# Layer 2 of a four-layer MoE kernel: from two pairs of batches to one pipeline over four batches

### What does this kernel compute?

```python
def _L2_cond_ref(x, w, W_base, b_base, As, Bs):          # SCALING = 2.0
    out = jnp.einsum('btc,oc->bto', x, W_base) + b_base
    h = jnp.einsum('btc,erc->bter', x, As)
    lora = jnp.einsum('bter,eor,be->bto', h, Bs, w)
    return out + lora * SCALING

def _L2_ffn_ref(hidden_states, w_router, W1, b1, W2, b2):
    B, S, D = hidden_states.shape
    k = int(S * CAPACITY_FACTOR)                          # 0.5
    scores = jnp.einsum('bsd,d->bs', hidden_states, w_router)
    top_scores, top_idx = jax.lax.top_k(scores, k)
    weights = jax.nn.sigmoid(top_scores)
    selected = jnp.take_along_axis(hidden_states, top_idx[:, :, None], axis=1)
    h = jax.nn.gelu(jnp.einsum('bkd,df->bkf', selected, W1) + b1)
    processed = jnp.einsum('bkf,fd->bkd', h, W2) + b2
    update = weights[:, :, None] * processed
    ...
x = x + _L1_ffn_ref(_L1_cond_ref(x, cond_8, ...), ...)
x = x + _L2_ffn_ref(_L2_cond_ref(x, cond_8, ...), ...)
x = x + _L3_ffn_ref(_L3_cond_ref(x, cond_8, ...), ...)
```

### What does the change do?

Layer 2 loops over four batches. The eight FFN steps of batch b carry the chain of batch b + 1 between them: transposes after step 2, low-rank and base products after step 5, the way back after 6, the scores after 7; ScalarE and VectorE have their parts in the same places. Four chunks of 1280 columns hold the FFN weights and a quarter each of the conditioning weights. They are loaded once, split by ScalarE and VectorE, and stay in the four slots of the ring. GpSimd has only the gathers left in layer 2, all in a row, each batch's slots released by the transposes of two batches ahead. Each token tile's gather has its own semaphore, and so `combine` and the transposes go tile by tile. The functions whose body is not shown (`low_rank_back`, `scores2`, `l2_down`, `weights_of_tokens`, `rank_tokens`, `select_tokens`, `token_weights`, `cond2_residue`) hold the statements of before for one batch.

```diff
-C_L2L, C_L2C, C_L2F, C_L2 = 0, 1, 2, 6
-CHUNKS = C_L1 + TILES1 + PAIRS * C_L2
-WIDTHS = ([1024] * 6 + [1536] * 4 + [1024] * 3) * PAIRS + [1024] * TILES1 + ([512] * 2 + [1024] * 4) * PAIRS
+C_L2, L2_CHUNKS, CW2 = C_L1 + TILES1, 4, 1024 + D
+CHUNKS = C_L2 + L2_CHUNKS
+WIDTHS = ([1024] * 6 + [1536] * 4 + [1024] * 3) * PAIRS + [1024] * TILES1 + [CW2] * L2_CHUNKS
 ACT_SPLIT = [C_PAIR * it + c for it in range(PAIRS) for c in range(C_L0C + 2, C_QKV + 2)] + [
-    *range(C_L1, C_L1 + TILES1)]
...
-            for it in range(PAIRS):
-                if it > 0:
-                    chunk(l2_chunk(it, C_L2L), A["l2l"], 512)
-                chunk(l2_chunk(it, C_L2C), A["l2c"], 512)
-                for c in range(4):
-                    chunk(l2_chunk(it, C_L2F + c), A["l2"][c], 1024)
+            for c in range(2):
+                chunk(C_L2 + c, A["l2"][c], CW2)
+                for j in range(TILES1 - Y_LAG + 3 * c, min(TILES1 - Y_LAG + 3 * c + 3, TILES1)):
+                    store_y(j)
+            for c in range(2, L2_CHUNKS):
+                chunk(C_L2 + c, A["l2"][c], CW2)
 
...
-                split(l2_chunk(0, c))
             for i in range(4):
                 pool.wait_ge(*y_out[i](0, (TILES1 + 3 - i) // 4))
             pool.wait_ge(*idx_tiles(0, 1))
-            for b in range(2):
+            for b in range(BATCH):
+                if b >= 2:
+                    pool.wait_ge(*accT_ready(b - 2, 1))
                 for t in range(NT):
                     for j in range(TOP1):
                         gather(b, t, j)
-            for it in range(PAIRS):
-                for c in range(C_L2):
-                    if it > 0 or c > 1:
-                        split(l2_chunk(it, c))
-                    if it == 0 and c >= 2:
-                        t = c - 2
-                        for u in U:
-                            if t == 0:
-                                pool.wait_ge(*accT_ready(0, 2 * u + 2))
-                            for j in range(TOP1):
-                                gather(2 + u, t, j)
 
...
+            def rows_transposed(b):
+                u = b % 2
+                if b >= 2:
+                    pe.wait_ge(*x2_done(b - 2, 1))
+                for t in range(NT):
+                    pe.wait_ge(*combined(b, t + 1))
+                    for m in range(KD):
+                        mm = nc.tensor.transpose(B(u, 2 + m)[:, tok(t)], grow(u, t, 0)[:, P * m:P * m + P], ident[:])
+                mm.then_inc(accT_ready.sem, 1)
+            def low_rank_and_base(b):
+                u = b % 2
+                pe.wait_ge(*w_ready(0, CHUNKS))
+                pe.wait_ge(*x2_lo(b, 1))
+                for k in range(KD):
+                    mm = mm3(B(u, 2)[:], *part2(0, k), x_hi[u][:, k, :], x_lo[u][:, k, :], k == 0, k == KD - 1)
+                mm.then_inc(hA_ready.sem, 1)
+                for m in range(KD):
                     for k in range(KD):
...
+            def l2_up(b, m):
+                u, (wh, wl) = b % 2, weights2(m // 2)
+                if m >= 2:
+                    pe.wait_ge(*f2_hid(b, m - 1))
+                else:
+                    pe.wait_ge(*l2c_x(b, m + 1))
...
+            def l2_down(b, m):
+                u, (wh, wl) = b % 2, weights2(m // 2)
+                pe.wait_ge(*f2_hid(b, m + 1))
+                if m == 0:
+                    pe.wait_ge(*sc_sb(b, 1))
...
+            rows_transposed(0)
+            low_rank_and_base(0)
+            low_rank_back(0)
+            scores2(0)
+            for b in range(BATCH):
                 for m in range(8):
...
+                    l2_up(b, m)
+                    if m >= 1:
+                        l2_down(b, m - 1)
+                    if b + 1 < BATCH:
+                        if m == 2:
+                            rows_transposed(b + 1)
+                        elif m == 5:
+                            low_rank_and_base(b + 1)
+                        elif m == 6:
+                            low_rank_back(b + 1)
+                        elif m == 7:
+                            scores2(b + 1)
+                weights_of_tokens(b)
+                l2_down(b, 7)
...
+            for c in range(L2_CHUNKS):
+                g = C_L2 + c
+                act.wait_ge(*raw_in[g % 2](0, g // 2 + 1))
+                act.wait_ge(*y1_ready(0, TILES1 - W_SLOTS + c + 1))
+                nc.scalar.activation(w_hi[g % W_SLOTS][:, 0:CW2], raw[g % 2][:, 0:CW2], ACT.Copy
+                                     ).then_inc(w_hi_act.sem, 1)
+            def x2_round(b):
+                act.wait_ge(*x2_added(b, 1))
+                nc.scalar.activation(x_hi[b % 2][:], xT[b][:], ACT.Copy).then_inc(x2_hi.sem, 1)
...
+            for b in range(BATCH):
+                u = b % 2
                 for m in range(8):
...
+                    act.wait_ge(*f2_ready(b, m + 1))
+                    nc.scalar.activation(B(u, m % 2)[:], B(u, m % 2)[:], ACT.Gelu_apprx_tanh,
+                                         bias=vec("b1", m)).then_inc(f2_gelu.sem, 1)
+                    act.wait_ge(*f2_gelu(b, m + 1))
+                    if m >= 4:
+                        act.wait_ge(*f2_down(b, m - 3))
+                    nc.scalar.activation(hid_hi[u][:, m % 4, :], B(u, m % 2)[:], ACT.Copy).then_inc(f2_hi.sem, 1)
+                    if b + 1 < BATCH:
+                        if m == 3:
+                            x2_round(b + 1)
+                        elif m == 5:
+                            low_rank_round(b + 1)
+                        elif m == 6:
+                            cond2_round(b + 1)
+                        elif m == 7:
+                            scores2_out(b + 1)
+                    elif m == 2:
+                        act.wait_ge(*x2_done(1, 1))
+                        for a in range(2):
+                            nc.scalar.activation(x_hi[a][:], xT[a][:], ACT.Copy).then_inc(x3_hi.sem, 1)
+                    elif m >= 6:
                         act.wait_ge(*raw_in[m - 6](0, CHUNKS // 2 + 1))
...
+                        act.wait_ge(*f2_down(b, 2 * (m - 6) + 2))
                         nc.scalar.activation(w_hi[m - 6][:], raw[m - 6][:], ACT.Copy).then_inc(d3_hi.sem, 1)
...
+                    if m == 5:
+                        act.wait_ge(*sel_ready(b, 1))
+                        nc.scalar.activation(st[u][:, 6, :], st[u][:, 3, :], ACT.Exp,
+                                             scale=-1.0).then_inc(sig_exp.sem, 1)
+                act.wait_ge(*wbc_ready(b, 1))
+                nc.scalar.activation(G[u][:, T:2 * T], B(u, 0)[:], ACT.Copy).then_inc(wbc_sb.sem, 1)
...
+            for c in range(L2_CHUNKS):
+                g = C_L2 + c
+                dve.wait_ge(*w_hi_act(0, ACT_SPLIT.index(g) + 1))
+                v.tensor_tensor(w_lo[g % W_SLOTS][:, 0:CW2], raw[g % 2][:, 0:CW2],
+                                w_hi[g % W_SLOTS][:, 0:CW2].bitcast(F32), ALU.subtract).then_inc(w_ready.sem, 1)
+            v.tensor_scalar(cond_er[:], cond_er[:], SCALING2, None, ALU.mult).then_inc(er_scaled.sem, 1)
+            dve.wait_ge(*er_scaled(0, 1))
+            def combine(b, t):
                 u = b % 2
...
+            def add_experts(b):
+                dve.wait_ge(*accT_ready(b, 1))
+                for m in range(KD):
+                    ins = v.tensor_tensor(xT[b][:, m, :], xT[b][:, m, :], B(b % 2, 2 + m)[:], ALU.add)
+                    if m < KD - 1:
+                        step(ins)
+                ins.then_inc(x2_added.sem, 1)
+                dve.wait_ge(*x2_added(b, 1))
+            def x2_residue(b):
+                dve.wait_ge(*x2_hi(b, 1))
+                v.tensor_tensor(x_lo[b % 2][:], xT[b][:], x_hi[b % 2][:].bitcast(F32),
+                                ALU.subtract).then_inc(x2_lo.sem, 1)
...
+            def add_ffn(b):
+                u = b % 2
+                dve.wait_ge(*f2_down(b, 8))
...
+            for t in range(NT):
+                combine(1, t)
+            for b in range(BATCH):
+                u = b % 2
                 for m in range(8):
...
+                    dve.wait_ge(*f2_hi(b, m + 1))
+                    v.tensor_tensor(hid_lo[u][:, m % 4, :], B(u, m % 2)[:], hid_hi[u][:, m % 4, :].bitcast(F32),
+                                    ALU.subtract).then_inc(f2_hid.sem, 1)
+                    if m == 0 and b > 0:
+                        add_ffn(b - 1)
+                    if m == 3 and b + 1 < BATCH:
+                        add_experts(b + 1)
+                    if m < NT:
+                        rank_tokens(b, m)
+                    if m == 4:
+                        if b + 1 < BATCH:
+                            x2_residue(b + 1)
+                        select_tokens(b)
+                    if m == 5:
+                        if b + 2 < BATCH:
+                            combine(b + 2, 0)
+                            combine(b + 2, 1)
+                        if b + 1 < BATCH:
+                            low_rank_residue(b + 1)
```

(185 more changed lines are left out.)

130 lines of the change are left out of this document (16 added, 114 removed).

### What did one profiled run look like?

The page is one execution under the profiler, slowest core; times in us unless marked ns, Lnnn a source line. Parts: engine busy times, 40 slices in busy tenths (PEclk is TensorE's granted clock), DMA queues, the critical chain, the costliest instruction groups (busy, mean ns, idle before and its releaser), DMA issues.

```text
span 1652.4 us, 18474 instructions
## 1 busy us (share of the span) xinstructions
PE 1330.1 (80%) x6484; PEld 1118.2 (68%) x6484; DVE 1064.1 (64%) x1881; ACT 550.7 (33%) x871; POOL 721.3 (44%) x342
## 2 busy tenths in 40 slices
PE   5999889998984888449598888987889889966628
PEld 4898676897764777437477777766677677755416
DVE  7598666598662544257664323589569955995984
ACT  2302213202213676304244435434443344322001
POOL 3320114520035555566123433477547644763552
PEclk9898988797977999869899999999999999977858
DMA  5300002300036888523111322221222222100001
GB/s 168 138 27 13 26 26 80 99 26 1 1 105 219 232 248 238 168 82 96 35 47 43 117 77 77 77 77 58 70 71 83 70 71 71 64 13 26 26 25 38
DMA packets 53099, 133.45 MB, mean 81 GB/s; under 512 B 6528, under 2 KB 30096, under 8 KB 52880
## 3 DMA queue, kind: packets, MB, share of 16 engines
q1 hardware_dynamic: 45168, 114.58, 22.1%
q0 software_dynamic: 4608, 12.59, 2.4%
q10 hardware_dynamic: 3232, 5.11, 0.9%
HBM read 109.97 MB, written 22.28 MB: 80 GB/s over the span
## 4 chain that ended last, share of the span: by engine, by line
PE 42%; DVE 22%; POOL 13%; issue 10%; ACT 6%; DMA 6%; SPq 0%; ACTq 0%; DVEq 0%; POOLq 0%
PE bank L357 13%; PE bank L361 12%; PE bank L360 12%; DMA raw<-in_l1e 5%; POOL w_lo L549 4%; DVE G L379 3%; POOL VW L379 3%; DVE bank L1856 2%; ACT w_hi L1252 2%; DVE acc L1880 2%; POOL w_lo L496 2%; POOL xs L504 2%; DVE F L1880 1%; PE bank L679 1%; POOL w_last L496 1%
## 5 line engine op out<-in xcount | busy, mean ns | idle before, releaser
L549 POOL TENSOR_TENSOR w_lo<-raw,w_hi 128x1536 fp32r<-128x1536 f32 x48 | 168.8, 3517 | 282.7 <-ACT w_hi L1252 260.7
L357 PE MATMUL bank<-x_hi,w_hi 128*128 128x512 f32 (+1 forms) x560 | 224.5, 401 | 78.1 <-POOL w_lo L549 37.7
L360 PE MATMUL bank<-x_lo,w_hi 128*128 128x512 f32 (+1 forms) x560 | 216.5, 387 | 0.0
L361 PE MATMUL bank<-x_hi,w_lo 128*128 128x512 f32 (+1 forms) x560 | 216.0, 386 | 0.0
L357 PEld LDWEIGHTS bank<-x_hi,w_hi 128*128 128x128 f32 x560 | 112.4, 201 | 110.8 <-POOL w_lo L549 48.1
L496 POOL TENSOR_TENSOR w_lo<-raw,w_hi 128x1024 fp32r<-128x1024 f32 (+2 forms) x57 | 140.0, 2456 | 83.4 <-ACT w_hi L1099 81.6
L357 PE MATMUL bank<-hid_hi,w_hi 128*128 128x512 f32 x328 | 133.2, 406 | 20.1 <-DVE hid_lo L1705 9.1
L493 POOL CAST w_hi<-raw 128x1024 fp32r<-128x1024 f32 (+2 forms) x21 | 22.7, 1079 | 262.3 <-issue 206.7
L360 PE MATMUL bank<-hid_lo,w_hi 128*128 128x512 f32 x328 | 131.1, 400 | 0.0
L361 PE MATMUL bank<-hid_hi,w_lo 128*128 128x512 f32 x328 | 130.8, 399 | 0.0
L361 PEld LDWEIGHTS bank<-x_hi,w_lo 128*128 128x128 f32 x560 | 111.9, 200 | 20.2
(11 more groups left out here) (398 smaller groups left out, 3568.8 us busy)
## 6 DMA issues: line engine op xcount, KB each, us to landing
raw<-in_skill SPq DMA_DIRECT2D x32, 768.0 KB, 4.2
raw<-in_l1e SPq DMA_DIRECT2D x38, 513.0 KB, 4.7
raw<-in_shared SPq DMA_DIRECT2D x16, 768.0 KB, 4.2
base<-xs SPq DMA_DIRECT2D x38, 256.0 KB, 3.6
ys<-F SPq DMA_DIRECT2D x38, 256.0 KB, 5.1
K<-in_l3e SPq DMA_DIRECT2D x16, 512.0 KB, 3.6
raw<-in_l0c SPq DMA_DIRECT2D x12, 512.0 KB, 3.7
raw<-in_qkv SPq DMA_DIRECT2D x8, 768.0 KB, 4.7
```

Of the source, the lines that this page charges most:

```text
L357: i = nc.tensor.matmul(out, sh, mh, start=first, stop=False)
L360: nc.tensor.matmul(out, sh, ml, start=False, stop=False)
L361: return nc.tensor.matmul(out, sl, mh, start=False, stop=last)
L549: nc.gpsimd.tensor_tensor(w_lo[n % W3_SLOTS][:], raw[n % 2][:], w_hi[n % W3_SLOTS][:].bitcast(F32), ALU.subtract).then_inc(w_ready.sem, 1)
```

### How fast was the old version?

| what | us |
|---|---|
| median of 3 runs (1649.92 to 1655.11) | 1653.46 |
| the profiled execution | 1654.2 |
| its span | 1652.4 |
| PE busy | 1330.1 (80%) |
| DVE busy | 1064.1 (64%) |
| ACT busy | 550.7 (33%) |
| POOL busy | 721.3 (44%) |

### Faster or slower?

The edit saved 1.6% of the run time.

The changed kernel took 1626.7 us (median of 4 runs, 1622.99 to 1630.77), against 1652.16 us for the kernel before in the same comparison. The ratio is 0.984, with a 95% interval of 0.9811 to 0.9868. Predicted were 1625 us, between 1610 and 1642.

The account below looks back on a forecast made before the run. Dependence, not an engine, was taken to bound layer 2. First hid_lo near 728 us plus batches of 139 us put its end near 864, 30 us earlier less 2 for gaps: 1625 us, between 1610 and 1642.

Parts of the forecast that it names:

- The time ahead of the first step: Layer 2, before its first FFN step: Y's last rows stored by 686 us, first hid_lo of step 0 near 728.
- Combining and transposing by tile: Layer 2, ahead of its first FFN step: combining and transposing as gathered tiles land saves 4 us.
- the split taken away: Ahead of layer 2's gathers: removing the two-chunk weight split saves about 3 us.
- Batches of 34, 37, 36 and 32 us: Layer 2's four batches from first hid_lo: the larger of TensorE's and VectorE's work, added by steps, 139 us in all.
- full lock step: Layer 2's batches: TensorE and VectorE in lock step with little slack; 2.7 us against VectorE's 3.1 in the first four steps.
- The 1 us more that batch 1 was given than batch 2: Layer 2's per-batch forecast: batch 1 was given 37 us, batch 2 was given 36 us.
- The way to the other side: Slower case, chance 0.05: a lone batch cannot hide 2.4 us from up to down product; 42 us over 32 steps, 1667 us.
- The end: Layer 2's end: near 864 us, 30 us earlier than before, less 2 us for semaphore gaps rounded away.
- Layer 3 moves as a block: Layer 3, after layer 2: starts the same way as before and moves as a block.
- Weights once: Layer 2, rival raised in the experiments: weights loaded once and GpSimd's relief are the gain; no chance given.

### Why was the prediction right, and where its terms were off?

The main cause: the chain of the next batch (transposes, expert sum, low-rank and base products, scores) now runs while TensorE is busy with the FFN steps of the batch ahead. Shown by one run that kept all else of the change and only put this chain behind the steps: it took 1655.07 us, 0.9997 (0.9976 to 1.0019) of the kernel before, where the changed kernel took 1626.7 us, 0.984. In the traces that lengthens the three distances between the batches' first hid_lo (the residue that VectorE makes in each FFN step) from 107.5 to 131.0 us, 23.5 us, nearly all of the 24.5 us that layer 2 had gained.

Against the kernel before, nearly all of the gain stands ahead of the first FFN step: 22.2 of the 24.5 us. There, 19.6 us come from the first low-rank product to the first hid_lo (35.7 us before, 16.1 us after), as batch 1's chain no longer stands between the two, and 2.6 us from earlier. Behind the first hid_lo, hiding the chains of batches 2 and 3 only just pays: the 44.8 us between the last hid_lo of the first pair and the first of the second are gone, but the lone batches' steps take longer and there are three short boundaries, and 2.2 us are left.

Point by point:

- **The time ahead of the first step.** The forecast was gathers from 686 us on and the first hid_lo near 728 us, 42 us later; it was 684.55 and 725.16, 40.6 us. Two terms in it were off. Combining and transposing by tile was put at 4 us; with both tied to the whole batch again, the first low-rank product came 5.8 us later. The wait between layer 1's last `F` and the first gather shrank by 2.6 us (6.2 to 3.6), where 3 were forecast for the split taken away. The gathers themselves lost 1.8 us that were not foreseen (18.3 instead of 16.5 us from the first start to the last landing); 1.25 us of it are one gather's issue on GpSimd, which took 2.20 instead of 0.95 us beside a weight residue that the change moved to VectorE.
- **Batches of 34, 37, 36 and 32 us by adding, step by step, the larger of TensorE's and VectorE's work.** Measured were 32.9, 37.3 and 37.3 us, and 33.1 us from the last batch's first hid_lo to the last write of x; 140.6 us against 139. The sum is close, and one step in it is not right: that VectorE, at 3.1 us in each of a batch's first four steps, is the longer engine there. That figure took two of the three ranking operations at their means before, 920 and 564 ns. Their medians are 752 and 282 ns, and a few operations of up to 2.05 us raise the means. In the changed kernel VectorE's steps 1 and 2 of batch 1 took 2.5 us each (hid_lo at 763.58 and 766.10 us), less than the 2.7 us of twelve matmuls. Only step 0, with the sum of the batch before, is VectorE's, at 5.5 us where 6 were forecast. With the ranking cut to 32 columns, batches got 0 to 2.7 us shorter, 7.5 us in all, although 16.9 us of VectorE's work were gone; in full lock step nearly all of that would have come back. In batches 1 and 2 the 2.7 us are 1.1 us of TensorE's wait in step 1 and 1.6 us of TensorE's busy time, whose granted clock was 0.95 there and 1.00 with the ranking cut. The 1 us more that batch 1 was given than batch 2 did not show: batch 2 has no combines between its steps and took the same 37.3 us. TensorE, busy for 33.0 of the 37.3 us of batch 2, is nearer to being the bound.
- **The way to the other side, one batch alone not hiding 2.4 us from up to down product.** It was priced at 1.3 us in each of 32 steps. TensorE's waits for hid_lo in layer 2 grew from 7.7 to 17.3 us, 0.3 us a step; it exists and is a quarter of what it would take.
- **The end.** 2 us were put aside for gaps. The last sum alone lost 3.9 us, since VectorE's additions took 2.17 and 3.09 us instead of 0.70 us each while GpSimd worked beside them. That layer 2 ended at 865.8 us, where 864 and the 2 us for gaps were forecast, is luck in part. Counted from a first hid_lo at 728, the 139 us end at 867 and not at 864; the sum had lost 3 us. The first hid_lo came 2.8 us sooner than forecast (the gathers 1.5 us sooner, the steps 1.4 us sooner against them), and that made up for the slip.
- **Layer 3 moves as a block.** It took 757.7 us before and 755.4 us after, from the last write of x in layer 2 to the end.
- **Weights once.** The sum gave it nothing beyond the earlier gathers. With the second pair's weights loaded and split over 32 of their columns in the kernel before, the time was 1657.36 us, 1.0009 (0.9983 to 1.0035) of it. No run isolates what moving the first pair's splits to ScalarE and VectorE is worth.

The two ranking operations in the kernel before, with minimum, median and maximum in ns:

```profile
L1796 DVE SCALAR_TENSOR_TENSOR G<-G,st,K x16: 750/752/2051, 753.7 to 863.6; 128x512 f32<-128x512 f32 x16
```

```profile
L1792 DVE SCALAR_TENSOR_TENSOR G<-G,ident x16: 279/282/1752, 752.5 to 862.4; 128x128 f32<-128x128 f32 x16
```

The clock took part. In the kernel whose chain runs behind the steps, TensorE waited 4.0 us for the residue of x at each of the three boundaries. Behind these waits matmuls of 512 columns started 0.43 us apart for 4 to 5 us (at the second boundary after three faster ones), at a granted clock of 0.50 to 0.53, which is the level of 1.2 GHz, and 0.23 us apart after that, at 1.00 (2.4 GHz). The Trainium skill, "TensorE: Matmul & The Clock Gate", section "Wait — 56ns, not 53.3ns?", gives 426.7 ns at 1.2 GHz and 215.7 ns at 2.4 GHz for this size; the trace agrees at the lower clock and is a little above the page at the higher one, 0.23 us. For the same 594 matmuls of layer 2, TensorE was busy for 144.4 us before, 140.0 us after and 145.4 us with the chain behind the steps. So some 4.5 us of the gain can be shorter matmuls, which the prediction did not list apart; that the clock makes up all of it was not tested. The mean granted clock does not tell: it was 0.84, 0.90 and 0.89 in these three, idle time included, and the last of them gained nothing.

### What carries over to other kernels?

A serial chain between two stages costs by its own length and, to a smaller part, by the slow clock of the matmuls behind it (an estimate for the first boundary: 12 matmuls at 0.43 instead of 0.23 us, 2.4 us of 15). Spread over the steps of the batch ahead, three boundaries of 20.6 to 22.5 us became 6.4 us each, although the steps of the three batches that carry a chain got 5 to 9 us longer. Before crediting a change with the work that it removes, look who waits for that work: 28.5 us of GpSimd's time went in layer 2, and the kernel that keeps all of that but runs the chain behind the steps took the time of the kernel before. Means hide outliers: a step priced from mean durations made VectorE look longer than TensorE where it was not. A pipeline's pace by "the larger of two engines at each step" gave a good total here, but to learn which engine sets it, take work away from one and read the distance from batch to batch.

### What did the runs show of the hardware?

GpSimd and VectorE hold each other up in SBUF. In four kernels (the changed one and three of its variants) VectorE's 128x512 additions with both operands in SBUF took 2.1 and 3.1 us while GpSimd subtracted beside them, and 0.69 us both before the change, where GpSimd stood idle beside them, and with GpSimd held back; VectorE's operation between the two, with an operand in PSUM, kept its 0.75 us. Held back, GpSimd's two operations stretched the next VectorE operations from 0.42 to 2.62 and 3.52 us, although those have one input in SBUF only. Not every such operation is held up: in the kernel before, a ranking operation of VectorE with one SBUF input that also sums its result kept 0.75 us inside a GpSimd split of 2.40 us, and the next one, with two, took 2.04 us instead of 0.75 us.

```profile
761.45 2.40 POOL L496 TENSOR_TENSOR w_lo<-raw,w_hi 128x1024 fp32r<-128x1024 f32 x1
```

```profile
761.57 0.75 DVE L1794 TENSOR_SCALAR_CACHE_REDUCE G<-G,st 128x512 f32<-128x512 f32 x1
...
762.36 2.04 DVE L1796 SCALAR_TENSOR_TENSOR G<-G,st,K 128x512 f32<-128x512 f32 x1
```

It works the other way too, though the traces alone say so: a gather's issue on GpSimd took 2.20 instead of 0.95 us when a weight residue of 1.49 us had started on VectorE 0.11 us earlier. In the four variants an issue that started 0.1 to 0.2 us behind such a residue took 2.11 to 2.24 us.

```profile
688.25 1.49 DVE L1799 TENSOR_TENSOR w_lo<-raw,w_hi 128x1280 fp32r<-128x1280 f32 x1 [3.83 <-ACT w_hi L1225]
```

```profile
688.36 2.20 POOL L506 DMA_INDIRECT VW<-ys,idx  x1 [0.30 <-issue]
```

The Trainium skill, "GPSIMD Engine Reference", section "Key points", says that GpSimd shares its SBUF interfaces with VectorE and contends with instructions that have two SBUF inputs or run in a two-port mode. The long additions agree with the first of these. As for the second, the runs show only that one-input operations were held up, and not in which mode they ran.
